# A graph layer in one kernel: the tile's span taken apart ahead of the transposes, and the load of the next end ahead of a row scatter

**Trace summary.** How to read it: one execution, slowest core, us unless ns; L and a number is a source line. 1 busy time by engine, 2 the same in 40 slices (tenths; PEclk the granted TensorE clock), 3 DMA queues, 4 the chain that set the end, 5 groups by cost and what they waited for, 6 DMA issues and landing times.

```text
span 1367.6 us, 31449 instructions
## 1 busy us (share of the span) xinstructions
PE 1084.7 (79%) x5701; PEld 776.8 (57%) x5702; DVE 821.3 (60%) x2770; ACT 546.6 (40%) x1411; POOL 918.1 (67%) x965
## 2 busy tenths in 40 slices
PE   2769877668768788878878888888888888888795
PEld 2446654435435555556555666566665666567695
DVE  6754442557556667567566566566666666666443
ACT  4832221223223333334244444444455544555442
POOL 4646777777777776777767777777766776651731
PEclk9579998889878888999799899999999999999998
DMA  7594333435445455556566555666666655553762
GB/s 231 181 286 132 104 105 105 147 116 153 144 146 153 148 158 174 155 155 189 154 183 182 164 183 178 179 213 185 188 180 191 199 175 171 181 171 108 237 211 83
DMA packets 141591, 228.97 MB, mean 167 GB/s; under 512 B 29600, under 2 KB 86593, under 8 KB 141488
## 3 DMA queue, kind: packets, MB, share of 16 engines
q0 software_dynamic: 42800, 115.65, 28.5%
q1 hardware_dynamic: 97454, 111.65, 26.5%
q10 hardware_dynamic: 1234, 0.66, 0.2%
HBM read 194.77 MB, written 34.81 MB: 168 GB/s over the span
## 4 chain that ended last, share of the span: by engine, by line
issue 27%; POOL 27%; PE 17%; DVE 13%; DMA 6%; DVEq 5%; ACT 3%; POOLq 2%; SPq 1%; ACTq 0%; PEldq 0%
POOL shared L597 25%; PE pY L1062 4%; PE pH L1071 4%; DMA shared<-table,idx 4%; PE pA L940 3%; DMA shared<-in_L_ffn_w_dram 1%; DVEq L1396 1%; DVEq L1391 1%; POOL rows L558 1%; PE pH L914 1%; DVE shared L1443 1%; DVE shared L1577 1%; PE pX L1039 1%; DVE stats L1516 1%; PE pT L993 1%
## 5 line engine op out<-in xcount | busy, mean ns | idle before, releaser
L597 POOL DMA_INDIRECT shared<-table,idx x784 | 765.9, 977 | 290.9 <-issue 257.8
L940 PE MATMUL pA<-shared,onehot 128*128 x976 | 265.9, 402 | 114.4 <-POOLq L577 63.9
L940 PEld LDWEIGHTS pA<-shared,onehot 128*128 x976 | 93.7, 100 | 265.6 <-issue 208.4
L1383 DVE TENSOR_TENSOR onehot<-tile_iota,dst_t 128x512 f32 x244 | 160.1, 694 | 103.9 <-PE pA L940 67.6
L1062 PE MATMUL pY<-w2s,shared 128*128 x832 | 198.8, 393 | 11.6 <-issue 11.2
L1071 PEld LDWEIGHTS pH<-shared 128*128 128x128 f32 x1664 | 193.9, 192 | 6.1 <-DMA shared<-in_L_ffn_w_dram 3.6
L1071 PE MATMUL pH<-shared 128*128 128x128 f32 x1664 | 195.4, 275 | 1.8 <-DMA shared<-in_L_ffn_w_dram 1.8
L1062 PEld LDWEIGHTS pY<-w2s,shared 128*128 128x128 f32 x832 | 158.2, 195 | 35.7 <-issue 14.6
L785 ACT ACTIVATE shared<-pH,b1s 128x128 f32<-128x128 f32 x416 | 116.4, 373 | 86.4 <-PE pH L1071 74.6
L1443 DVE RECIPROCAL shared<-shared 128x256 f32<-128x256 f32 x49 | 85.9, 1753 | 37.2 <-ACT shared L735 32.9
L1425 DVE TENSOR_SCALAR tile_iota<-tile_iota 128x128 f32<-128x128 f32 x48 | 12.9, 269 | 144.8 <-PE pA L940 96.0
(11 more groups left out here) (252 smaller groups left out, 1674.7 us busy)
## 6 DMA issues: line engine op xcount, KB each, us to landing
shared<-in_L_ffn_w_dram SPq DMA_DIRECT2D x104, 512.0 KB
shared<-table,idx POOLq DMA_INDIRECT x784
w2s<-in_L_ffn_w_dram SPq DMA_DIRECT2D x8, 1024.0 KB, 7.3
rows<-rows_sb SPq DMA_DIRECT2D x7, 1040.0 KB, 15.6
shared<-rows SPq DMA_DIRECT2D x52, 130.0 KB
shared<-in_L_ffn_b_dram SPq DMA_DIRECT2D x52, 128.0 KB
shared<-in_x_dram SPq DMA_DIRECT2D x12, 512.0 KB, 8.3
table<-w2s SPq DMA_DIRECT2D x12, 512.0 KB, 4.5
```

Of the source, the lines that this page charges most:

```text
L597: g.indirect_dma_start(gathered[:, s * G + j, :], None, table[:, :], bass.IndirectOffsetOnAxis(ap=idx[:, q * G % IDX + j:q * G % IDX + j + ...
L940: m = pe.matmul(pA[:, :], one_of[j][:, bass.ds(one, P)], got_of[j][:, bass.ds(got, 2 * D)], start=False, stop=final and j == G - 1)
L1383: v.tensor_tensor(onehot[:, n % OQ, :, :], tile_iota[:, :].rearrange("p (a n) -> p a n", a=1).broadcast_to([P, G, P]), dst_t[:, bass.ds(ch ...
```

**Timings so far.**

| what | value |
|---|---|
| time, median of three | 1368.47 us (1365.92 to 1371.94) |
| the profiled execution, its own time | 1369.36 us |
| its span | 1367.6 us |
| granted TensorE clock, mean | 0.914 |
| TensorE busy, share of the span | 79% |
| GpSimd busy | 67% |
| VectorE busy | 60% |
| ScalarE busy | 40% |
| chain that ended last | issue 27%, GpSimd 27%, TensorE 17%, VectorE 13%, DMA 6% |

**Computes.**

```python
# N = 6250 rows, D = 256, E = 100000 edges (src random, dst sorted and denser at low rows)
def gnn(x, W, b, src, dst):
    m = (x @ W + b)[src]
    summed = segment_sum(m, dst, N)
    deg = segment_sum(ones, dst, N)
    return summed / maximum(deg, 1.0)[:, None]

def mix(x, ...):                      # linear attention, 8 heads of 32
    q, k, v = elu(x @ wq + bq) + 1, elu(x @ wk + bk) + 1, x @ wv + bv
    kv, k_sum = einsum('blhd,blhe->bhde', k, v), sum(k, axis=1)
    return (einsum('blhd,bhde->blhe', q, kv) / (q . k_sum + 1e-6)) @ wo + bo

def ffn(h, ...):                      # top-1 of 8 experts, at most 977 rows each
    idx, prb = argmax(softmax(h @ gate_w + gate_b)), its probability
    y = relu(h @ w1[idx] + b1[idx]) @ w2[idx] + b2[idx]
    return y * prb * kept

xn = layernorm(x)
x = x + gnn(xn) + mix(xn)
x = x + ffn(layernorm(x))
```

**Change tried.** On GpSimd the semaphore increment that stood behind every branch of `pick` stands once behind each scatter, and `events` adds one to the tile number and loads the next tile's end before it does the event. On TensorE the two ring offsets wrap by compare, multiply and subtract in place of a remainder; `sum_start` (load of the span, divisions, skipped steps) comes before the transposes `turn_sums` and `turn_rows`, and the matmul that zeroes `pA` is a function of its own behind them.

```diff
--- before.py
+++ after.py
@@ -526,7 +526,6 @@
                     pick(t, h, f)
                 with g.Else():
                     pick((t[0], t[1] + h), n - h, f)
-                g.sem_inc(S["pool_hold"], 1)
 
             def finish(r):
 
@@ -540,6 +539,7 @@
                                          fin[:, b, :], None,
                                          bounds_check=N - 1, oob_is_err=False).then_inc(S["fin_sc"], 16)
                 pick((g.snap(r % FB), 0), FB, send)
+                g.sem_inc(S["pool_hold"], 1)
 
             def send_kept(j):
 
@@ -566,9 +568,10 @@
 
 
                 with g.While(lambda: g.snap(tend) < f - LAG + 1):
-                    event(g.snap(tile))
+                    t = g.snap(tile, min_val=0, max_val=NT - 1)
                     g.reg_add(tile, tile, 1)
-                    load_end(tend, g.snap(tile, min_val=0, max_val=NT) + BEHIND)
+                    load_end(tend, t + (BEHIND + 1))
+                    event(t)
                 g.sem_inc(S["pool_hold"], 1)
 
             def report(s, count):
@@ -930,10 +933,10 @@
                 def add(f, final):
                     pe.wait_ge(S["relayed"], f)
                     pe.reg_add(got_r, got_r, G * 2 * D)
-                    pe.reg_alu(got_r, got_r, RING * 2 * D, ALU.python_mod)
+                    pe.reg_sub(got_r, got_r, (pe.snap(got_r) >= RING * 2 * D) * (RING * 2 * D))
                     pe.wait_ge(S["oh_ready"], pair_r)
                     pe.reg_add(one_r, one_r, G * P)
-                    pe.reg_alu(one_r, one_r, OQ * G * P, ALU.python_mod)
+                    pe.reg_sub(one_r, one_r, (pe.snap(one_r) >= OQ * G * P) * (OQ * G * P))
                     got = pe.snap(got_r, min_val=0, max_val=(RING - G) * 2 * D)
                     one = pe.snap(one_r, min_val=0, max_val=(OQ - 1) * G * P)
                     for j in range(G):
@@ -957,6 +960,8 @@
                             pe.wait_ge(S["relayed"], f)
                             pe.sem_inc(S["slots"], 1)
                         pe.sem_inc(S["pe_hold"], 1)
+
+                def sum_zero():
 
                     pe.matmul(pA[:, :], zero16, any16, start=True, stop=False)
 
@@ -1110,18 +1115,21 @@
                         expert(t - T0 - 1)
                     if work:
                         hidden(t - T0)
+                    if inner or t + 1 < NT:
+                        sum_start(load_span(t + 1))
                     if inner or t < NT:
                         ins = turn_sums(t)
                     if turn:
                         ins = turn_rows(t - T0 + 1)
                     ins.then_inc(S["t_ps"], 1)
                     if inner or t + 1 < NT:
-                        sum_start(load_span(t + 1))
+                        sum_zero()
                         if not inner and t < ATT:
                             ticks_of(t)
                         sum_rest()
 
                 sum_start(load_span(0))
+                sum_zero()
                 for t in range(KB - 1):
                     project(t)
                 for t in range(NT):
```

**Outcome.** Change in run time: -0.30%.

| | before | after |
|---|---|---|
| time, median of 16 runs | 1368.43 us | 1364.39 us |
| ratio after / before | | 0.9970, 95% interval 0.9957 to 0.9983 |
| span of the profiled execution | 1367.6 us | 1364.7 us |
| granted TensorE clock, mean | 0.914 | 0.918 |
| TensorE / GpSimd / VectorE busy | 79 / 67 / 60% | 79 / 67 / 60% |

The change is 4.0 us faster, 0.30%, with an interval from 0.17 to 0.43%. Forecast were 9 us.

The account below looks back on a forecast made before the run. The prediction took GpSimd's row gathers to set the pace up to about 1181 us and TensorE after that. 1368.5 - 6 (GpSimd) - 5 (TensorE) = 1357.5, with 2 us allowed for gains taken back 1359.5 us, range 1348 to 1369.

Parts of the forecast that it names:

- GpSimd's term: GpSimd's row scatters: semaphore increments out of the buffer choice and an earlier end load save 0.3 us at some 20 events, 6 us.
- up to 1181 us GpSimd sets the pace: Whole kernel up to about 1181 us: GpSimd's row gathers set the pace, one gather per 1.25 us; after that TensorE.
- The mean gap of 1.25 us ahead of a scatter: GpSimd's idle time ahead of its scatters, 61.4 / 49 = 1.25 us, given with the scatters' cost beyond their own 1.02 us.
- TensorE's term: TensorE's start of the sum before the transposes: about 1.0 us less per tile, counted for the last five or so, 5 us.
- The forecast's way to the other side: TensorE's ring offset wraps: 0.1 us more each, two per add, some 60 adds, 12 us, about 1376 us; slower had chance 0.08.
- The direction and the range: Whole kernel: 1348 to 1369 us; chances 0.58 for faster by over 0.5%, 0.34 within, 0.08 slower.
- The allowance of 2 us: Whole kernel: 2 us added to the summed 1357.5 us for gains that the other engines take back, giving 1359.5 us.

**Why 9 us were forecast and 4 came.**

The main cause: between 890 and 1240 us, where most of both gains was to be made, a turn of the loop is as long as VectorE needs for it on average, and neither part of the change touches VectorE. A late turn of three adds took 15.3 us before and 15.3 us after; the last 18 turns together took 277.6 and 276.5 us. With VectorE's load of 0.79 us put under other work, and nothing of the change made, the kernel fell by 9.7 us and those turns to 267.2 us; with two further VectorE operations per job the changed kernel rose by 26 us. The stretch is not uniform: up to about 930 us TensorE's turns had neither a gap nor a wait for the join (13.9 us with three adds, 15.4 with four), and from 963 us on VectorE's pace is plain.

VectorE was busy only 66% of the stretch from 890 to 1185 us (194.6 of 295 us), less than GpSimd (209 us) and TensorE's matmuls (251 us): its turn is a chain of some forty small operations, many of them awaited before the next, and of sequencer work. The Trainium skill, in "Perfetto Trace Analysis", section "Identifying the Most-Contended Engine", takes the engine with the highest occupancy for the one to optimise first; for TensorE it does not go by matmul time but by MFU, its share of peak arithmetic, and the time of weight loads (here 185 us). The measurements differ: by occupancy GpSimd comes before VectorE, and VectorE set the pace.

**GpSimd's term, 6 us (0.3 us for each of 20 scatters): mis-sized, because it was counted over stretches where GpSimd had room.** The mechanism held: with the load of the next end ahead of the wait, the gap behind a scatter fell from as much as 1.2 to 1.5 us to the usual 0.3. The gaps lost 9.1 us in the trace, more than the 6 that were put down (2.8 to 0.3 us up to 890 us, 8.4 to 1.8 us behind it). But 6.6 of the 9.1 lie behind 890 us, where the next scatter's row is not ready earlier; there the idle time ahead of the scatters grew by 7.8 us. What could count is the 2.5 us ahead of it, and the GpSimd part alone measured -1.8 us (interval -4.8 to +1.1). The statement "up to 1181 us GpSimd sets the pace" is the step that failed: it was read from the chain of waits between 440 and 700 us. When twelve more semaphore increments behind each scatter added 12 us of gaps behind 890 us, the last 18 turns grew by 1.2 us. The mean gap of 1.25 us ahead of a scatter, on which the forecast leaned too, is no sign of the pace: 32 of its 61.4 us stand ahead of four scatters at the very end.

**TensorE's term, 5 us: the gap closed and was worth nothing in those turns.** The forecast took 1.0 us from each of the last five turns, since TensorE alone was on the chain there; this is the second step that failed. The size of the gap was right. With the start of the sum ahead alone, TensorE lost 22 us of idle time ahead of the zeroing matmuls and the adds between 890 and 1240 us, about 1 us per turn, and its transposes waited 19.9 us more for VectorE's join. In the full change the new wrap fills half of this wait, and 0.7 to 1.0 us are left in most late turns of three adds. The gap was the shadow of VectorE's work: in the kernel before, TensorE's sequencer stood at the wait for the join and only then came to the load and the divisions. When the join is not late, this work is done under the expert matmuls, and the zeroing matmul follows the transposes without a gap, in the trace before, from 560 to 920 us. The part alone measured -2.2 us (-4.4 to 0.0). Where a gain of it would come from is not shown; in the trace before, four turns between 430 and 530 us had 0.4 to 0.65 us ahead of the zeroing matmul, 2.0 us together, and none in the trace with this part alone, but two turns there then wait 0.37 us for the join.

**The wrap.** The forecast's way to the other side was that compare and multiply cost more than a remainder, 12 us by 60 adds and two wraps. They do cost more: the gap between adds grew by 0.1 us, and a turn in which TensorE waits for nobody by 0.45 us with three adds and 0.6 us with four. The time did not: the wrap alone measured -2.5 us (-4.8 to -0.1), and its removal from the changed kernel made no difference (ratio 0.9976 against 0.9970). VectorE's average pace holds both. With the remainder in the changed kernel the late turns of four adds take 15.1 us in place of 15.8, those of three adds 15.6 in place of 15.2, since the join is then later for TensorE, and the 18 turns together 278.3 against 276.5 us. With the new wrap TensorE's room is nearly used up: a second wrap on top made those 18 turns 16 us longer.

**The direction and the range held.** 1364.4 us lies in 1348 to 1369 us, and faster it was, but by 0.3% or 4.0 of the 9 us. There is luck in it: neither term came in where it was counted, and where the 4 us did come from is not shown: the two traces differ by 1.1 us in the last 18 turns, and the three parts, measured at about 2 us each, cannot be told apart. The allowance of 2 us "for gains that the other engines take back" had the right idea and was far too small: 9.1 us of GpSimd's gaps and about 1 us per late turn of TensorE's were closed, and 4 us came.

**What to carry to other kernels.**

Before a gap is priced, ask what the engine does in the stretch right after it: here one engine's "issue" gap was the shadow of another's late result, and closing it turned it into a wait. Compare the length of a whole turn with the work of every engine in it, awaits and sequencer rows included; the engine whose turn has no wait for another engine is the pace, however low its busy share. Here the traces before and after list no wait of VectorE between 963 and 1225 us that another engine's work ended. A small cost added on purpose tells which engine it is, if it is small against the room that is tested, and if what it really added is read from its trace: 0.7 us per turn of VectorE told, 4.1 us per scatter did not, and what was meant as 0.8 us per scatter added 0.4.

**What the runs showed of the hardware.**

- A load of one word into a GpSimd register took 0.29 us, of three words into VectorE's 0.79 us. Three single loads into VectorE's registers, each behind an operation in flight, took 0.8 us off a gap of 2.1 us between VectorE's operations.
- A semaphore increment has a row of 17 ns on GpSimd, but 59 of them widened a gap by 4.1 us, 69 ns each; 12 of them widened it by 0.4 us on the mean, and many gaps not at all.
- Per add on TensorE, 0.15 us of semaphore increments and 0.37 us of register arithmetic, by their sequencer rows, both widened the gap between adds from 0.55 to 1.0 us.
